# Own buffers for the last attention group, a new order of loads, and gate and up projections in parts

### Which function is being tuned?

```python
# 1. cross attention over 12,544 context rows (no head split)
Q, K, V = ln(x) @ Wq + bq, ctx @ Wk + bk, ctx @ Wv + bv
x = x + (softmax(Q @ K.T) / 16) @ V
# 2. gated delta rule and a mixture of 8 small experts
h_in = ln(x)
qkvz = zrms(h_in) @ W_qkvz            # then causal convolution of 4 taps, silu, q and k normalised
core = gated_delta_rule(q, k, v, g, beta)     # 8 heads of 128 x 128
h = h_in + (rms(core) * gate_norm * silu(z)) @ W_out
x2 = zrms(h)
route = top-2 of softmax(x2 @ W_router), normalised
x = x + h + sum_e route_e * (silu(x2 @ W_gate_e) * (x2 @ W_up_e)) @ W_down_e
# 3. mixture of 8 experts of width 1024
xf = ln(x)
gate = softmax over the top 2 of relu(xf @ rw1 + rb1) @ rw2 + rb2
x = x + sum_e gate_e * (relu(xf @ W1_e + b1_e) @ W2_e + b2_e)
```

### Which lines change?

- The third part of the early constants and the level masks are loaded after the eighth context group instead of after the fourth; the first five parts of the late weights follow in five steps one after another instead of in every second step. Behind the scores the weights of experts 0 and 1 come first, then the other late parts, which wait for the end of attention, then experts 2 and 3, which wait for the gate and up projections.
- The last attention group has its own probabilities, their hi and lo parts, and its own context parts; its transposes stand ahead of the matmuls of the group before, and its exp stands before the copies of that group.
- The gate and up weights and x2 are split into hi and lo; each projection is three float32r products of two matmuls each instead of two float32 matmuls.
- The route is computed as weight * (e1 + e2) + weight * th * (e1 - e2), with the scale taken in earlier; a silu of one element is put before the tanh.
- The first state of the inverse is a multiplication by the mask and an addition, instead of a predicated copy.
- Three convolution taps are put before an operation on k and one behind it; some semaphores are merged.

```diff
+TABLES_AT = 3
+            overlay.enter_context(nc.sbuf_tensor("other_groups", [P, 3 * GT * D], F32))
+            PT_last = [overlay.enter_context(nc.sbuf_tensor(f"probsT_last_{part}", [P, GK], F32R)) for part in ("hi", "lo")]
...
+            GU = parts(overlay, "gate_up", 2 * DC * E * P)
+        assert 4 * DC * E * P <= (SLOTS - W_SLOTS) * EXPERT_N
...
+        probs_last = R1[:, 2 * GT * D:2 * GT * D + GK]
+        ctx_last = [part[:, :].rearrange("p (t d) -> p t d", d=D) for part in T_parts]
...
-            early_part(2, "tables_in")
-            sp.dma_start(level_sb, levels).then_inc(s["tables_in"], 16)
-
             next_T(0, 0)
             for i in range(NG - RING):
                 if i + 1 < NG - RING:
                     next_T(i + 1, (i + 1) % RING)
                 next_N(i, i % RING)
-                if i % 2 == 0:
-                    part(i // 2, "late_in")
+                if i == TABLES_AT:
+                    early_part(2, "tables_in")
+                    sp.dma_start(level_sb, levels).then_inc(s["tables_in"], 16)
+                if TABLES_AT < i <= TABLES_AT + FIRST_PARTS:
+                    part(i - TABLES_AT - 1, "late_in")
 
             sp.wait_ge(s["scores_ready"], NG)
+            for j in range(W_SLOTS):
+                expert_w1(j)
+                expert_w2(j)
+            sp.wait_ge(s["pv_done"], NG)
             for i in range(FIRST_PARTS, LATE_PARTS):
                 part(i, "late2_in")
-            for j in range(SLOTS):
+            for j in range(W_SLOTS, SLOTS):
                 if j == W_SLOTS:
-                    sp.wait_ge(s["pv_done"], NG)
+                    sp.wait_ge(s["gu_mm"], 4)
                 expert_w1(j)
                 expert_w2(j)
...
-            attend(NG - 2, (NG - 2) % RING, end=18)
-            probs_transposes(NG - 1)
-            attend(NG - 2, (NG - 2) % RING, first=18)
+            probs_transposes(NG - 1, last=True)
+            attend(NG - 2, (NG - 2) % RING)
             attend_last(NG - 1, (NG - 1) % RING)
...
+            gate_up_lo(0)
+            gate_up_lo(1)
             for b in range(2):
                 pool.wait_ge(s["ms_done"], b + 1)
                 nc.gpsimd.tensor_tensor(s_("f", 4 * b, 4 * b + 4), s_("ms", 4 * b, 4 * b + 4), s_("marks", 7, 8).to_broadcast([P, 4]), ALU.pow)\
                     .then_inc(s["f_done"], 1)
+            gate_up_lo(2)
+            gate_up_lo(3)
...
-            def gate_up(b, o, w):
-                wide(bank[o + b][:, :], lambda c: half(xT, c), lambda c: w[:, c, 512 * b:512 * (b + 1)]).then_inc(s["gu_mm"], 1)
+            pe.wait_ge(s["x2_hi"], 2)
+
+            def gate_up(i):
+                w, b = GATE_UP[i]
+                pe.wait_ge(s["gu_hi"], i + 1)
+                terms = [(u, v, c) for u, v in ((0, 0), (0, 1), (1, 0)) for c in range(DC)]
+                for t, (u, v, c) in enumerate(terms):
+                    if t == DC:
+                        pe.wait_ge(s["gu_lo"], i + 1)
+                    if t == 2 * DC:
+                        pe.wait_ge(s["x2_lo"], 2)
+                    last = nc.tensor.matmul(bank[3 + 2 * w + b][:, :], half(x2_parts[u], c), gate_up_parts[v][:, w, c, b, :],
+                                            start=(t == 0), stop=(t == len(terms) - 1))
+                last.then_inc(s["gu_mm"], 1)
...
             exps(NG - 2, (NG - 2) % RING)
-            probs_hi_parts(NG - 2)
             g, at = NG - 1, slice(0, 4)
             act.wait_ge(ctx_in[g % RING], 16 * (g // RING + 1))
-            act.wait_ge(s["pv_done"], g - 1)
-            nc.scalar.activation(ctxNv[0][:, g % 2, at], ring[:, g % RING, at], ACT.Copy).then_inc(s["ctx_hi"], 1)
-            exps(NG - 1, (NG - 1) % RING)
-            probs_hi_parts(NG - 1)
+            act.wait_ge(s["scores_ready"], NG)
+            nc.scalar.activation(ctx_last[0][:, at], ring[:, g % RING, at], ACT.Copy).then_inc(s["ctx_hi"], 1)
+            b, r = g % 2, g % RING
+            act.wait_ge(s["max_ready"], g + 1)
+            nc.scalar.activation(probs_last.rearrange("p (z k) -> p z k", z=2), psum[:, 2 * b:2 * b + 2, 0:HALF], ACT.Exp,
+                                 bias=s_("nb", b, b + 1), accum_out=s_("rowsum", b, b + 1)).then_inc(s["exp_done"], 1)
+            probs_hi_parts(NG - 2)
...
             silu_z(0)
+            gate_up_hi(0)
             copy_xt(6)
             keep_columns(6)
+            gate_up_hi(1)
...
+                if b == 0:
+                    gate_up_hi(2)
             nc.scalar.activation(s_("spare", 0, 1), s_("eps", 3, 4), ACT.Sqrt).then_inc(s["act_chain"], 1)
             chain[0] += 1
+            gate_up_hi(3)
...
             nc.scalar.activation(s_("sd", 1, 2), s_("sd", 0, 1), ACT.Sqrt, scale=1.0 / D, bias=s_("eps", 2, 3)).then_inc(s["hsd_done"], 1)
+            nc.scalar.activation(s_("spare", 0, 1), s_("eps", 3, 4), ACT.Silu).then_inc(s["act_chain"], 1)
...
-            dve.wait_ge(s["pv_done"], g + 1)
-            V.tensor_copy(ctxNv[0][:, (NG - 1) % 2, at], ring[:, (NG - 1) % RING, at]).then_inc(s["last_hi"], 1)
+            V.tensor_copy(ctx_last[0][:, at], ring[:, (NG - 1) % RING, at]).then_inc(s["last_hi"], 1)
+            accumulate(g, g % 2)
             probs_lo_parts(g + 1)
...
-                V.copy_predicated(x0, mask.bitcast(U32), a).then_inc(s["x_done"], 1)
+                link(V.tensor_tensor(a, a, mask, ALU.mult))
+                V.tensor_tensor(x0, a, x0, ALU.add).then_inc(s["x_done"], 1)
...
+            V.tensor_scalar(half(x2_parts[0], 0), bank[1][:, 0:P], s_("w2p", 0, 1), None, ALU.mult).then_inc(s["x2_hi"], 1)
+            dve.wait_ge(s["x2_hi"], 2)
+            for c in range(DC):
+                V.scalar_tensor_tensor(half(x2_parts[1], c), bank[1 + c][:, 0:P], s_("w2p", c, c + 1), half(x2_parts[0], c),
+                                       ALU.mult, ALU.subtract).then_inc(s["x2_lo"], 1)
...
-                link(V.tensor_scalar(s_("w", 0, 1), s_("th"), 0.5, 0.5, ALU.mult, ALU.add))
-                link(V.tensor_scalar(s_("w", 1, 2), s_("th"), -0.5, 0.5, ALU.mult, ALU.add))
-                link(V.tensor_scalar(s_("e1"), s_("e1"), s_("w", 0, 1), None, ALU.mult))
-                return V.scalar_tensor_tensor(out, s_("e2"), s_("w", 1, 2), s_("e1"), ALU.mult, ALU.add)
+                return V.scalar_tensor_tensor(out, s_("lg"), s_("th"), s_("top"), ALU.mult, ALU.add)
...
+            link(gates(s_("route"), 1, s_("rs", 0, 1), s_("w", 0, 1)))
+            link(V.tensor_tensor(xh[:, :], x1[:, :], hh[:, :], ALU.add))
```

More of the change, by code:

```diff
@@ L90, in perceiver @@
                            (("w2_hi", 2 * FC * D), ("h_hi", 2 * FF))]
+        with ExitStack() as overlay:
+            overlay.enter_context(nc.sbuf_tensor("other_groups", [P, 3 * GT * D], F32))
+            PT_last = [overlay.enter_context(nc.sbuf_tensor(f"probsT_last_{part}", [P, GK], F32R)) for part in ("hi", "lo")]
         R1 = sb("ring", RING * GT * D)
@@ L135, in perceiver @@
         w_out = late_at("out", c=HV)
-        w_gate = late_at("gate", c=DC)
-        w_up = late_at("up", c=DC)
         w_down = late_at("down", c=E)
+        gate_up_32 = W_sb[:, LATE["gate"][0]:LATE["up"][1]].rearrange("p (w c b n) -> p w c b n", w=2, c=DC, b=2)
+        gate_up_parts = [part[:, :].rearrange("p (w c b n) -> p w c b n", w=2, c=DC, b=2) for part in GU]
+        x2_parts = [part[:, 0:D] for part in (h_hi, h_lo)]
         w_router = late_at("router", c=DC)
@@ L152, in perceiver @@
         probsT = [part[:, :].rearrange("p (t q) -> p t q", q=T) for part in PT]
+        probs_last = R1[:, 2 * GT * D:2 * GT * D + GK]
+        probsT_last = [part[:, :].rearrange("p (t q) -> p t q", q=T) for part in PT_last]
+        ctx_last = [part[:, :].rearrange("p (t d) -> p t d", d=D) for part in T_parts]
         AW = R1[:, 0:2048].rearrange("p (h a t) -> p h a t", h=HV, a=2)
@@ L210, in perceiver @@
             o_T o_copied att_ready
-            sd1_done xz_done xz_T xz_copied ba_done ba_read u_ready ln1p_first ln1p_exp rates_done
+            xz_T xz_copied ba_done ba_read u_ready ln1p_first ln1p_exp rates_done
             proj_bank tap0_done conv_done silu_done z_done zs_done
@@ L214, in perceiver @@
             an_T x_done t_mm t_done xt_T xt_done xx_mm zt_mm za_done zb_done o_mm osq_done ms_done f_done core_dve core_act zo_done raw_v core_T coreT_done
-            out_mm h_done hsd_done x2_done x2_T x2_copied lg_mm dm_in tanh_done gu_mm gact_done prod_done prod_T prodT_done
-            moe_mm xf_done xf_T xf_copied r1_mm rel_dve rel_act sc_mm gate_done gate_T gateT_done b2_mm
+            out_mm h_done hsd_done x2_done x2_T x2_copied x2_hi x2_lo gu_hi gu_lo lg_mm dm_in tanh_done gu_mm gact_done prod_done prod_T prodT_done
+            moe_mm xf_T xf_copied r1_mm rel_dve rel_act sc_mm gate_done gate_T gateT_done b2_mm
             h_mm w2_hi_done w2_lo_done h_act h_dve h_hi_done h_lo_done y_mm h0_done b2_added""".split()
@@ L222, in perceiver @@
         w2_in = [sem(f"w2_in{r}") for r in range(SLOTS)]
```

(125 more changed lines are left out.)

1 line of the change is left out of this document (removed).

### What did one profiled run look like?

How to read it: one execution, slowest core, us unless ns; L and a number is a source line. 1 busy time by engine, 2 the same in 40 slices (tenths; PEclk the granted TensorE clock), 3 DMA queues, 4 the chain that set the end, 5 groups by cost and what they waited for, 6 DMA issues and landing times.

```text
span 231.3 us, 4173 instructions
## 1 busy us (share of the span) xinstructions
PE 220.9 (96%) x1547; PEld 193.1 (83%) x1547; DVE 143.0 (62%) x343; ACT 142.3 (62%) x259; POOL 124.1 (54%) x82
## 2 busy tenths in 40 slices
PE   8999979999999999889989999989999999999994
PEld 7757858888888887779879999864789999999993
DVE  2246646666666667536995776434343759887783
ACT  5157677777777775636776555555316847777570
POOL 1139858889998888730799930300000544555550
PEclk9999999999999999999999999999999999999999
DMA  6999999999999704999980000000000686960000
GB/s 187 368 425 421 411 418 420 419 413 419 417 418 417 310 8 143 418 422 422 412 364 9 1 3 0 3 0 0 1 3 0 195 347 231 414 268 1 3 0 23
DMA packets 8532, 52.94 MB, mean 229 GB/s; under 512 B 953, under 2 KB 1218, under 8 KB 6466
## 3 DMA queue, kind: packets, MB, share of 16 engines
q1 hardware_dynamic: 8514, 52.69, 56.8%
HBM read 52.56 MB, written 0.13 MB: 228 GB/s over the span
## 4 chain that ended last, share of the span: by engine, by line
PE 74%; DVE 10%; DMA 7%; ACT 4%; issue 2%; POOL 2%; ACTq 1%; DVEq 0%; POOLq 0%
PE psum L474 26%; PE psum L554 11%; PE psum L808 8%; DMA late_sb<-in_ctx_T 7%; PE psum L469 6%; PE psum L530 5%; PE psum L465 3%; PE psum L688 3%; PE psum L701 3%; DVE work L1237 2%; POOL ctx_lo L382 2%; PE psum L731 2%; PE psum L572 1%; DVE ring L1304 1%; PE psum L759 1%
## 5 line engine op out<-in xcount | busy, mean ns | idle before, releaser
L382 POOL TENSOR_TENSOR ctx_lo<-ring,ctx_hi 128x1792 fp32r<-128x1792 f32 x13 | 52.6, 4045 | 14.1 <-ACT ctx_hi L874 14.1
L457 POOL TENSOR_TENSOR h_lo<-ring,h_hi 128x512 fp32r<-128x512 f32 x16 | 24.7, 1546 | 54.5 <-ACT h_hi L1072 48.4
L474 PE MATMUL psum<-late_sb,work 128*128 128x448 f32 x68 | 27.9, 542 | 0.7 <-DMA late_sb<-in_ctx_T 0.7
L474 PE MATMUL psum<-xT,late_sb 128*128 128x128 f32 x224 | 26.4, 276 | 0.1
L474 PEld LDWEIGHTS psum<-xT,late_sb 128*128 128x128 f32 x224 | 25.6, 192 | 0.3 <-DVE xT L1418 0.3
L881 ACT ACTIVATE probsT_hi<-psum 128x512 fp32r<-128x512 f32 (+1 forms) x28 | 13.7, 541 | 19.4 <-PE psum L469 18.1
L874 ACT ACTIVATE ctx_hi<-ring 128x1792 fp32r<-128x1792 f32 x13 | 22.1, 1701 | 3.5 <-DMA ring<-in_ctx 3.5
L1132 DVE TENSOR_REDUCE smalls<-psum 128x1 f32<-128x896 f32 x14 | 15.3, 1092 | 14.3 <-PE psum L530 9.1
L1156 DVE TENSOR_TENSOR probsT_lo<-psum,probsT_hi 128x512 fp32r<-128x512 f32 (+1 forms) x28 | 16.2, 619 | 8.5 <-ACT probsT_hi L881 8.4
L474 PEld LDWEIGHTS psum<-late_sb,work 128*128 128x128 f32 x68 | 11.9, 190 | 9.1 <-issue 8.7
L469 PE MATMUL psum<-early_sb,work 128*128 128x128 f32 x122 | 17.1, 274 | 0.2 <-ACT work L1026 0.2
(11 more groups left out here) (265 smaller groups left out, 492.4 us busy)
## 6 DMA issues: line engine op xcount, KB each, us to landing
late_sb<-in_ctx_T SPq DMA_DIRECT2D x14, 896.0 KB, 14.0
ring<-in_ctx SPq DMA_DIRECT2D x14, 896.0 KB, 13.2
late_sb<-in_late SPq DMA_DIRECT2D x10, 825.0 KB, 10.8
late_sb<-in_experts SPq DMA_DIRECT2D x8, 1024.0 KB, 10.3
late_slots<-in_experts SPq DMA_DIRECT2D x8, 1024.0 KB, 12.3
early_sb<-in_early SPq DMA_DIRECT2D x1, 512.0 KB, 3.8
early_sb<-in_early SPq DMA_DIRECT2D x1, 465.0 KB, 17.9
work<-in_levels SPq DMA_DIRECT2D x1, 416.0 KB, 20.2
```

What stands on the lines that cost most here:

```text
L382: nc.gpsimd.tensor_tensor(ctxNv[1][:, r % 2], ring[:, r], ctxNv[0][:, r % 2], ALU.subtract).then_inc(s["ctx_lo"], 1)
L457: nc.gpsimd.tensor_tensor(hT[1][:, e % 2, at, :], h32[:, at, :], hT[0][:, e % 2, at, :], ALU.subtract).then_inc(s["h_lo_done"], 1)
L474: last = nc.tensor.matmul(o, lhs(c), rhs(c), start=(c == 0), stop=(c == n - 1))
```

### What were the times without the change?

| | |
|---|---|
| Time, median of 3 runs | 231.6 us (231.24 to 232.49) |
| Profiled execution, its own time | 233.11 us |
| Span of the profiled execution | 231.3 us |
| TensorE matmuls | 220.9 us busy (96%) |
| VectorE | 143.0 us (62%) |
| ScalarE | 142.3 us (62%) |
| GpSimd | 124.1 us (54%) |
| Loads | 52.94 MB, mean 229 GB/s |

### What did the forecast say?

TensorE was taken to bound nearly the whole kernel, with short idle gaps. The terms summed as 231.6 - 1.3 - 1.9 - 0.7 - 0.8 = 226.9 us; predicted 226.8 us, 8 times in 10 between 225.3 and 229.0.

### Did it help?

The edit saved 1.3% of the run time.

The kernel with the change takes 228.77 us (median of 9 runs, 228.14 to 230.46), the kernel before 231.5 us in the same series (9 runs, 231.1 to 233.04). The ratio is 0.9867, with a 95% interval of 0.984 to 0.9895: 3.1 us faster, 2.4 to 3.7. The two medians alone are 2.7 us apart, inside the same interval. The forecast said 226.8 us, between 225.3 and 229.0.

What follows compares the result with a forecast made beforehand.

Steps and rivals of the forecast that it cites:

- Start of attention: TensorE waits 0.74 us for a ctx_T load, 0.57 us for its low part; moving two loads behind gains 1.3 us.
- End of attention: Last group's matmuls: with buffers of its own, copies finish earlier and the last 21 matmuls follow directly; gain 1.9 us.
- First state: Inverse's first state: two predicated copies, 2.55 us, become four plain operations of 0.42 us with two links; gain 0.7 us.
- Gate and up: Second stage: split projections take 1.45 for 1.73 us, but TensorE waits for VectorE's products until near 159.1; gain about 0.8 us.
- The costs that the forecast feared: Slower case, near 233 us, chance 0.03: extra 1.28 us table load, conversions delaying ScalarE and GpSimd, new waits in attention.

### Why the forecast had the right direction and promised too much

The kernel became 3.1 us faster (2.4 to 3.7; 2.7 by the two medians), not the 4.7 us of the forecast. The main cause of the gain is that two serial stretches got shorter: the end of attention, 11.07 to 9.62 us, because the last group's transposes and copies no longer stand between its matmuls and those of the group before, and the gate and up stage, 13.95 to 12.77 us, because the matmuls cost less. Together they are 2.6 us of the gain. With the last group's buffers and order put back alone the stretch was 11.06 us again and the kernel took 229.59 us, against 228.77 with the whole change; with plain float32 gate and up matmuls alone the other stretch was 13.99 us and the kernel took 229.39 us. The main cause of the shortfall is the 1.3 us that the forecast gave to the order of the loads at the start.

**Start of attention: the step that failed.** The forecast gave the new order of loads 1.3 us, the two waits of TensorE near 30 us in the one trace it had. A second trace of the unchanged kernel has neither: the load landed at 28.68 us and not at 30.39, and the span is 229.6 us instead of 231.3. With the new order of loads alone the kernel took 231.37 us against 231.99 (ratio 0.9976, 0.9949 to 1.0004), and the changed kernel with the old order 229.58 us (ratio 0.9886, against 0.9867 with the new). The twelfth group began 88.79, 87.08 and 87.76 us into the span in three traces with the old order, and 86.81 to 87.14 in five with the new. So the mechanism is there, tables ahead of a group that is waited for, but its price differs between executions, from next to nothing to 1.7 us, and the first trace was a dear one. Its own time told so: 233.11 us beside a median of 231.6. In the times it is worth about 0.5 us, and that isn't clear of zero. What sets the price in an execution was not found.

**End of attention: right mechanism, 1.45 for 1.9 us.** The last group, with buffers of its own, follows directly on the one before, as forecast. What was missed is a copy of VectorE, which the change put ahead of the accumulation. It lasts 2.29 us there and ends 0.41 us behind the GpSimd instruction that was running when it began, so some 0.4 us seem to be its own and the rest a wait. TensorE then waited 0.35 us for low parts behind it. With the copy moved behind them the stretch took 9.38 instead of 9.62 us. That settles 0.24 of the missing 0.45 us. Beyond that a new order of this work has nothing to give: TensorE was idle for 1.30 of the old 11.05 us, and with the copy moved it is idle for 0.03 us.

**First state: 0.45 for 0.7 us.** Two predicated copies became two multiplications and two additions, each taken at 0.42 us. The multiplications took 0.43 us, but the additions, which write the state, 0.64 and 0.61 us; why was not tested. The four operations took 2.07 us for the old 2.55.

**Gate and up: 1.2 for 0.8 us.** In split parts a projection fell from 1.73 to 1.38 us (forecast: 1.45). Up to the transposes of the first products it took 6.07 instead of 6.82 us, 0.75 less, of which the forecast had about 0.5, because it let VectorE's products end later than they did; then 0.35 for the fourth projection. With plain matmuls the route was ready 4.14 us behind the transposes, and TensorE still had 2.7 us of matmuls to go, so the shorter route alone gains nothing. With the cheap matmuls the chain does run over the route, so there it counts; the cheap matmuls with the old route were not tried. That this term was too small is luck for the total: the other three were to give 3.9 us and gave 2.1 in the stretches, and without its surplus of 0.4 us the time would be near 229.2 us, an estimate, just outside the range.

**The costs that the forecast feared, further table loads and conversions in the way of other work, did not appear; a small other one did.** Loading experts 2 and 3 only behind the gate and up projections, and the conversions on ScalarE and GpSimd, delayed nothing: from level 1 of the inverse to the transposes of x2 it takes 30.97 us for 30.98 (and 30.97 without the conversions), and the last mixture 61.99 for 61.99. One table load of 1.28 us serves silu and tanh. But the time is 2.1 to 2.2 us longer than the span in all nine executions of the changed kernel and 1.7 to 1.9 us longer before, so 0.3 us are lost outside the span, a place that the forecast did not look at. With the last group's buffers put back alone, or with plain gate and up matmuls alone, it is 1.7 to 1.9 us again; with the old order of loads, or the copy moved, it stays at 2.1 to 2.2. The number of instructions does not decide it: 4203 with the buffers put back, 4199 with the change. The cause is open.

Between the second trace of before and the trace of after, the stretches give 0.24 + 1.45 + 0.45 + 0.01 + 1.18 = 3.33 us, less 0.30 us by which the first score came later in the trace of after: 3.0 us, the difference of the spans, 229.6 and 226.6. Less the 0.3 us outside the span that is 2.7 us, the difference of the medians, and inside the measured 2.4 to 3.7. Open is why kernels with the new order of loads too have single runs that are some 1.7 us longer (230.46 us beside a median of 228.77, 233.15 beside 231.37 with the new order alone). No such run of theirs was traced, so the loads near 30 us don't explain these.

### What carries over to other kernels?

Before a wait of one profiled execution goes into a sum, compare that execution's own time with the median: a wait that ends in a load is worth what most executions lose in it, and a second trace of the same kernel is the cheapest test of it. A serial stretch that runs on the engines alone repeated to 0.01 us between two traces here and can be taken at its face. A gain in the span is not yet a gain in the time: compare the two for both kernels. Cheaper matmuls and a shorter chain beside them pay only together with whatever ends last: look which of the two is last after the change, not before it. And before a new order of the same work is priced, look how long the engine that bounds the stretch is idle in it: here 1.30 us, where 1.9 were promised and at most 1.7 were had.

### What did the runs show of the hardware?

A copy of 128 x 768 float32 on VectorE from SBUF to SBUF ended 0.41 to 0.42 us behind the GpSimd instruction that was running when it began, in three places, and its duration in the trace was 1.12, 2.29 or 1.69 us accordingly; the wait is shown as busy time. The third is the kernel before:

```profile
88.55 4.05 POOL L382 TENSOR_TENSOR ctx_lo<-ring,ctx_hi 128x1792 fp32r<-128x1792 f32 x1 [0.82 <-ACT ctx_hi L874]
...
91.90 1.12 DVE L1184 CAST ctx_hi<-ring 128x768 fp32r<-128x768 f32 x1
```

GpSimd ends at 92.60, the copy at 93.02. The Trainium skill, SBUF — State Buffer, section SBUF: two separate sides, says that GpSimd and a VectorE instruction in a mode that uses two ports share a pair of ports by an exclusive lock, and that the one that comes second is blocked for the whole instruction of the other. The three places agree, if 0.4 us are the copy's own time; no run has the copy without a GpSimd instruction beside it.

The rate of the loads in the first 10 us was 257, 275 and 281 GB/s in three traces with the old order of loads, and the load that TensorE waited for in the first of them landed at 30.39, 28.68 and 29.38 us: the slowest start goes with the latest landing, but the fastest not with the earliest, so the rate at the start alone does not explain it.
